# An eight-layer attention stack: fewer waits on TensorE, a floor on VectorE, a mask row from the host, and new turns

### Which function is being tuned?

```python
# x: 64 sequences of 64 rows of 128; each layer adds tanh(gate) * f(layernorm(x))
x = x + tanh(g_xattn[0]) * L0_xattn(ctx, ln(x), mask)   # 8-head attention with source and target masks
x = x + tanh(g_ffn[0])   * L0_ffn(ln(x))                # two layers of local attention and a gated block
x = x + tanh(g_xattn[1]) * L1_xattn(ln(x), ctx, lens)
x = x + tanh(g_ffn[1])   * L1_ffn(ln(x))                # top-2 experts
x = x + tanh(g_xattn[2]) * L2_xattn(ctx, ln(x), mask)
x = x + tanh(g_ffn[2])   * L2_ffn(ln(x))                # ternary weights
x = x + tanh(g_xattn[3]) * L3_xattn(ln(x), ctx)
x = x + tanh(g_ffn[3])   * L3_ffn(ln(x))                # ternary, convolution over rows

# L0_ffn, per layer: the floor that the change moves
def l2norm(t):
    return t / jnp.clip(jnp.linalg.norm(t, axis=-1, keepdims=True), 1e-12)
q, k, v = split(shift_token(x) @ wqkv)
q = l2norm(q) * q_scale; k = l2norm(k) * k_scale
# L0_xattn: the mask that the host lays out
tgt_trans = tgt_trans * tgt_mask[:, :, None]; src_trans = src_trans * src_mask[:, :, None]
```

### Which lines change?

TensorE no longer waits for stages that another of its waits implies. `take` is told the waits that come right behind it (`due`), and leaves out a bank's reader when a due wait on the same engine has a later turn, unless fillers stand between. GpSimd's turns are now followed like those of ScalarE and VectorE. All `settle` calls on TensorE are gone, and so are the waits for `l0f0_vs`, `l0f1_vs`, `l0a_vs`, `l3a_q` and `l3a_vs`. The floor of the squared norm was a Relu with a bias on ScalarE and a bias in the logarithm; now VectorE takes the maximum over pairs (sum, 1e-24). The mask row was a broadcast load of its own; now the host repeats it over 128 rows behind `head`, and it comes with the load `head1`. The first bias row is also laid out by the host, three times. ORDER, BANK_TABLE and WARM_TABLE are new (207 fillers before in the table, 204 after). The tables are cut here to a few lines.

```diff
 ORDER = {
     "pe": """
-        13001201321202311301210230023132013.01...23023213100212130312012310230210231310231023103010232022313
...
+        02132213213013020213212310310230201231.3.1..03002213123210120132302130132032101302321021301230303102
...
 WARM_TABLE = """
-means 6 0 0 0
-l0a_kv 0 4 0 0
...
-l1f_out 0 0 14 0
...
+means 1 0 0 0
+l0a_kv 14 0 0 0
...
+l0f0_v 12 0 0 14
...
-        head = sb("head", [P, sum(WIDTH.values()) + TILES * D])
+        head = sb("head", [P, sum(WIDTH.values()) + 2 * TILES * D])
-        den = sb("den", [P, TILES, 16])
+        den = sb("den", [P, TILES, 16, 2])
...
-            "first_bias": [(first_bias[:], d["bias"].rearrange("p j -> (p j)")[0:2 * D].partition_broadcast(3))],
+            "first_bias": [(first_bias[:], d["first_bias"])],
-            "masks": [(mask_row[:], d["mask_f"].partition_broadcast(P))],
...
-        FIRST = ("head0", "first_bias", "masks", "head1", "mask_rows", "bias")
+        FIRST = ("head0", "first_bias", "head1", "mask_rows", "bias")
...
-                    yield f"{n}_floor"
-                    tile(f"{n}_den")
-                    a.activation(den[:, s, :], den[:, s, :], ACT.Relu, bias=less_floor[:, 0:1]).then_inc(*done(f"{n}_floor"))
                     yield f"{n}_ln"
                     use(LN_SET)
                     tile(f"{n}_floor")
-                    a.activation(den[:, s, :], den[:, s, :], ACT.Ln, bias=floor[:, 0:1]).then_inc(*done(f"{n}_ln"))
+                    a.activation(rden[:, s, :], rden[:, s, :], ACT.Ln).then_inc(*done(f"{n}_ln"))
...
+            v.memset(den[:], 1e-24)
...
-                    v.tensor_reduce(den[:, s, :], wide_c[:, s, 0:2 * BANK].rearrange("p (g e) -> p g e", g=16),
+                    v.tensor_reduce(den[:, s, :, 0], wide_c[:, s, 0:2 * BANK].rearrange("p (g e) -> p g e", g=16),
                                     AX.X, ALU.add).then_inc(*done(f"{n}_den"))
+                    yield f"{n}_floor"
+                    tile(f"{n}_den")
+                    v.tensor_reduce(rden[:, s, :], den[:, s, :, :], AX.X, ALU.max).then_inc(*done(f"{n}_floor"))
...
-            past = {"act": -1, "dve": -1}
+            past = {"act": -1, "dve": -1, "pool": -1}
...
-                def take(name):
+                def take(name, *due):
 
 
                     bank, (_, n, readers) = bank_of(name, i), BANKS[name]
+                    fillers = WARM[name][i] if name in WARM else 0
+                    after = {PLACES[each][0]: places[PLACES[each][0]][each, i] for each in due
+                             if PLACES[each][0] in places} if not fillers else {}
                     for k in range(bank, bank + n):
                         for reader, of in held.get(k, ()):
-                            stage_of(reader, of)
+                            lane = PLACES[reader][0]
+                            if lane not in after or places[lane][reader, of] > after[lane]:
+                                stage_of(reader, of)
                         held[k] = [(reader, i) for reader in readers]
-                    for _ in range(WARM[name][i] if name in WARM else 0):
+                    for _ in range(fillers):
                         mm(ps_all[:, bank, 0:STILL], still[:, 0:P], still[:], start=True, stop=True)
...
                     yield f"{n}_pv"
-                    take(f"{n}_pv")
+                    take(f"{n}_pv", f"{n}_pts")
                     tile(f"{n}_pts")
-                    tile(f"{n}_vs")
-                    settle(pe, "pe_waits")
```

More of the change, by code:

```diff
@@ L67 @@
     "act": """
-        l0a_vs l0a_ht l0a_exp l0a_pts l0a_ots l0f0_hs l0f0_sq l0f0_vs l0f0_floor l0f0_ln l0f0_norm l0f0_qts l0f0_exp l0f0_pts l0f0_ots
-        l0f0_lts l0f0_bent l0f1_hs l0f1_sq l0f1_vs l0f1_floor l0f1_ln l0f1_norm l0f1_qts l0f1_exp l0f1_pts l0f1_ots l0f1_lts l0f1_bent
+        l0a_vs l0a_ht l0a_exp l0a_pts l0a_ots l0f0_hs l0f0_sq l0f0_vs l0f0_ln l0f0_norm l0f0_qts l0f0_exp l0f0_pts l0f0_ots
+        l0f0_lts l0f0_bent l0f1_hs l0f1_sq l0f1_vs l0f1_ln l0f1_norm l0f1_qts l0f1_exp l0f1_pts l0f1_ots l0f1_lts l0f1_bent
         l1a_ht l1f_ht l1f_tanh l1f_ots l2a_ht l2a_exp l2a_pts l2f_round l2f_qts l2f_bent l2g_round l2g_qts
@@ L78 @@
         l0a_st l0a_var l0a_y l0a_k l0a_qs l0a_max l0a_sub l0a_inv l0a_o l0a_x l0f_st l0f_var
-        l0f_y l0f0_den l0f0_turned l0f0_kn l0f0_max l0f0_sub l0f0_inv l0f0_o l0f0_y1 l0f0_st l0f0_var
-        l0f0_y l0f0_gated l0f0_x l0f1_den l0f1_turned l0f1_kn l0f1_max l0f1_sub l0f1_inv l0f1_o
+        l0f_y l0f0_den l0f0_floor l0f0_turned l0f0_kn l0f0_max l0f0_sub l0f0_inv l0f0_o l0f0_y1 l0f0_st l0f0_var
+        l0f0_y l0f0_gated l0f0_x l0f1_den l0f1_floor l0f1_turned l0f1_kn l0f1_max l0f1_sub l0f1_inv l0f1_o
         l0f1_y1 l0f1_st l0f1_var l0f1_y l0f1_gated l0f1_x l1a_st l1a_var l1a_y l1a_x l1f_st
@@ L129 @@
     "pe": """
-        13001201321202311301210230023132013.01...23023213100212130312012310230210312310231023103010232022313
-        3102012310312012310230210321303120323101213100220102132331103022303012231300223311020231301202131030
-        12023132131001212013301220133020320132132030223310210323
+        02132213213013020213212310310230201231.3.1..03002213123210120132302130132032101302321021301230303102
+        2013123210210323120310231032013230130210321312032131002201102233110023132010330202131321203021230121
@@ L133 @@
+        03313202011302132002130232120313103120321013030021231030
         """,
     "act": """
-        3.101022311021023032..103..1D01A23011212000D32132BC233031210A32C0123B302131..0120321.031111020002232
-        201233033312103201233021310203.231102101230123023130213002233110202103213012302313101002223133011120
-        13120023012302332103120301220332013210323
+        0212.31320123123010320..21D231B.3C.1B03212A133020001C2321103213003A.2D02131.23.02.101322230111303320
+        0102321103230103202313102031231202103120312013210330202131321321203012032010213313201200123211302032
@@ L138 @@
+        102330130210321120330102310231030
         """,
     "dve": """
[L140 to L143, removed]
@@ L144 @@
-        223333021233
+        .0232301.122.3112003213211033220011223322100331113300.22..010.13...32130201302.2.110.23231100233221.
+        20103.311332001.020133222010113213302030211022331100233222100311331322020023021333111310232313201021
+        2023202121321310121212303032310100102103023013130000323212120201212321323131313131303320201320221011
+        0203030302223120110010321330320103201012320131003300222222212132232113110311311301333232322000000000
+        11131312333000002130
         """,
@@ L146 @@
     "pool": """
-        31B02ADC102..3.1023D.A1.11000222333.CB1.02A3111000222333.1C023..D1B012302130230201123103231023
+        .B3D210213.C0.A2130BCD22213131300.0B..A213.CA0.D.221211333000.21302312301201302123102310302130
         """,
     "sp": """
-        ...............1...23.230011023
+        ...............1....23123001230
         """,
@@ L156 @@
 BANK_TABLE = """
-cum 1111 1 search
-plugs 4444 1 plug
-means 0000 1 centred
+cum 5555 1 search
+plugs 5555 1 plug
+means 5555 1 centred
 ternary_all 4444 1 steps
[L161 to L223, removed]
+l0a_kv 0213 1 l0a_k
+l0a_yt 1441 1 l0a_ht
+l0a_q 0554 1 l0a_qs
+l0a_sc 2264 2 l0a_sub
+l0a_pt 4110 1 l0a_pts
+l0a_pv 0466 2 l0a_o
+l0a_ot 5065 1 l0a_ots
+l0a_out 4617 1 l0a_x
+l0f0_yt 5546 1 l0f0_hs
+l0f0_qk 0206 2 l0f0_turned
+l0f0_v 5474 1 l0f0_vs
+l0f0_qkt 4660 2 l0f0_qts
+l0f0_sc 1422 2 l0f0_sub
+l0f0_pt 4666 1 l0f0_pts
+l0f0_pv 5605 2 l0f0_o
+l0f0_ot 0401 1 l0f0_ots
+l0f0_wo 4777 1 l0f0_y1
@@ new lines @@
+l0f0_sh 5405 1 l0f0_y
+l0f0_lt 2111 1 l0f0_lts
+l0f0_hid 6266 2 l0f0_gated
+l0f0_out 1444 1 l0f0_x
+l0f1_yt 0510 1 l0f1_hs
+l0f1_qk 2206 2 l0f1_turned
+l0f1_v 0451 1 l0f1_vs
+l0f1_qkt 5600 2 l0f1_qts
+l0f1_sc 2642 2 l0f1_sub
+l0f1_pt 6445 1 l0f1_pts
+l0f1_pv 1004 2 l0f1_o
+l0f1_ot 4772 1 l0f1_ots
+l0f1_wo 0460 1 l0f1_y1
+l0f1_sh 7701 1 l0f1_y
+l0f1_lt 2467 1 l0f1_lts
+l0f1_hid 0022 2 l0f1_gated
+l0f1_out 3314 1 l0f1_x
+l1a_yt 7772 1 l1a_ht
+l1a_out 3234 1 l1a_x
+l1f_yt 7770 1 l1f_ht
+l1f_lg 3042 1 l1f_o
@@ new lines @@
+l1f_ot 7377 1 l1f_ots
+l1f_out 3042 1 l1f_x
+l2a_yt 7774 1 l2a_ht
+l2a_sc 5041 2 l2a_sub
+l2a_pt 7077 1 l2a_pts
+l2a_pv 6340 1 l2a_o
+l2f_qt 3553 1 l2f_qts
+l2f_hid 4475 1 l2f_pre
+l2g_qt 5135 1 l2g_qts
+l2g_out 4223 1 l2g_x
+l3a_yt 2735 1 l3a_ht
+l3a_qkv 4600 2 l3a_part l3a_vs
+l3a0_sc 0426 2 l3a0_sub
+l3a1_sc 2204 2 l3a1_sub
+l3a0_pt 0022 2 l3a0_pts
+l3a0_pv 0767 1 l3a0_os
+l3a1_pt 5462 2 l3a1_pts
+l3a1_pv 3162 1 l3a1_os
+l3a_tt 6311 1 l3a_o
+l3a_ot 6265 1 l3a_ots
+l3a_out 5143 1 l3a_x
+l3f_qt 2222 1 l3f_qts
@@ L224 @@
+l3f_hid 5356 1 l3f_act
+l3g_qt 1122 1 l3g_qts
+l3g_out 2407 1 l3f_x
 """
 WARM_TABLE = """
-means 6 0 0 0
-l0a_kv 0 4 0 0
[L231 to L251, removed]
-l1f_out 0 0 14 0
-l2a_yt 4 0 0 0
@@ L254 @@
[L254 to L257, removed]
-l2g_out 0 0 0 2
[L259 to L266, removed]
+means 1 0 0 0
+l0a_kv 14 0 0 0
+l0a_yt 0 1 0 0
+l0a_q 0 1 4 0
+l0a_sc 1 3 2 3
+l0a_pt 0 0 2 1
```

(99 more changed lines are left out.)

### What did one profiled run look like?

One profiled execution on the slowest core, in us unless ns is written; L12 is line 12 of the kernel. 1 busy time (PEld: TensorE's weight loads), 2 busy tenths in 40 slices (PEclk: granted clock), 3 DMA queues, 4 the chain that ended last, 5 costly groups with the idle time before them and its releaser, 6 DMA issues.

```text
span 231.1 us, 5932 instructions; the slowest of 8 cores (226.7 to 231.1 us)
## 1 busy us (share of the span) xinstructions
PE 199.1 (86%) x2315; PEld 142.5 (62%) x2315; DVE 177.3 (77%) x505; ACT 128.4 (56%) x273; POOL 82.5 (36%) x152
## 2 busy tenths in 40 slices
PE   1088898689869999999799999998688989999995
PEld 0076585345658887655689889775465545785253
DVE  1346874899998762799987758889998999956863
ACT  2004658352856483776673632354698298884274
POOL 4044711179996240349912283420503100000100
PEclk9999999999999999999999999999999999999999
DMA  5992499000000000000000018903900000000001
GB/s 113 158 337 75 151 283 294 23 4 0 0 3 3 4 0 3 0 0 3 0 6 3 0 44 167 301 1 99 301 16 0 0 0 3 3 3 3 1 0 45
DMA packets 10468, 14.15 MB, mean 61 GB/s; under 512 B 5377, under 2 KB 7364, under 8 KB 10313
## 3 DMA queue, kind: packets, MB, share of 16 engines
q1 hardware_dynamic: 10009, 12.80, 20.1%
q10 hardware_dynamic: 432, 0.98, 1.7%
HBM read 13.50 MB, written 0.28 MB: 60 GB/s over the span
## 4 chain that ended last, share of the span: by engine, by line
PE 57%; DVE 21%; ACT 9%; DMA 5%; issue 5%; DVEq 1%; POOL 0%; ACTq 0%; POOLq 0%
PE ps_all L1474 8%; PE ps_all L1454 5%; PE ps_all L1824 5%; DMA source<-in_source 5%; PE ps_all L1622 4%; DVE wide_b L1222 3%; PE ps_all L1521 3%; PE ps_all L1548 3%; DVE wide_b L1216 3%; PE ps_all L1466 3%; DVE den L1205 3%; PE ps_all L1600 3%; PE ps_all L1631 2%; PE ps_all L1775 2%; PE ps_all L1509 2%
## 5 line engine op out<-in xcount | busy, mean ns | idle before, releaser
L602 POOL TENSOR_TENSOR rstd<-mv,minus_half 128x1 f32<-128x1 f32 x40 | 22.3, 559 | 108.9 <-DVE mv L1129 74.8
L1454 PE MATMUL ps_all<-still 128*128 128x256 bf16 x201 | 31.4, 276 | 2.6 <-DVE wide_b L1216 1.3
L602 POOL TENSOR_TENSOR wide_a<-wide_a,wide_b 128x512 f32<-128x512 f32 x16 | 21.4, 1354 | 13.1 <-DVE wide_b L1216 12.9
L1454 PEld LDWEIGHTS ps_all<-still 128*128 128x128 bf16 x201 | 18.9, 100 | 10.9 <-issue 2.6
L1151 DVE TENSOR_REDUCE mx<-ps_all 128x8 f32<-128x512 f32 (+1 forms) x24 | 20.6, 861 | 2.5 <-PE ps_all L1509 1.3
L841 ACT COPY wide_a<-ps_all 128x512 f32<-128x512 f32 (+1 forms) x24 | 17.0, 728 | 8.0 <-PE ps_all L1474 4.7
L1474 PE MATMUL ps_all<-ident,wide_b 128*128 128x128 f32 x128 | 18.9, 281 | 0.2 <-ACT wide_b L855 0.2
L855 ACT ACTIVATE wide_b<-wide_b 128x512 f32<-128x512 f32 (+1 forms) x20 | 14.4, 720 | 5.4 <-DVE wide_b L1154 5.2
L1474 PEld LDWEIGHTS ps_all<-ident,wide_b 128*128 128x128 f32 x128 | 13.9, 141 | 4.8 <-issue 2.8
L1622 PE MATMUL ps_all<-ht,w 128*128 128x128 f32 x96 | 16.6, 301 | 0.0
L841 ACT COPY wide_c<-ps_all 128x128 f32<-128x128 f32 (+2 forms) x24 | 11.7, 500 | 8.5 <-PE ps_all L1474 5.8
(11 more groups left out here) (252 smaller groups left out, 514.8 us busy)
## 6 DMA issues: line engine op xcount, KB each, us to landing
keep<-in_v SPq DMA_DIRECT2D x4, 512.0 KB, 6.0
w_qkv<-in_w_qkv SPq DMA_DIRECT2D x2, 768.0 KB, 10.0
w<-in_w SPq DMA_DIRECT2D x3, 384.0 KB, 11.1
k_three<-in_tern SPq DMA_DIRECT2D x1, 1024.0 KB, 6.0
k_three<-in_k SPq DMA_DIRECT2D x8, 128.0 KB, 6.1
keep<-in_k SPq DMA_DIRECT2D x1, 1024.0 KB, 9.1
source<-in_source ACTq DMA_DIRECT2D x2, 384.0 KB, 8.6
k_three<-in_conv_w SPq DMA_DIRECT2D x1, 768.0 KB, 11.1
```

What stands on the lines that cost most here:

```text
L602: return gp.tensor_tensor(o, a, b, op)
L1454: mm(ps_all[:, bank, 0:STILL], still[:, 0:P], still[:], start=True, stop=True)
```

### How long did it take before?

| | |
|---|---|
| median of 3 runs | 233.24 us |
| profiled execution: its time | 232.8 us |
| profiled execution: span of its slowest core | 231.1 us |
| spans of the 8 cores | 226.7 to 231.1 us |
| PE (TensorE matmul) busy | 199.1 us (86%), 2315 matmuls |
| DVE (VectorE) busy | 177.3 us (77%), 505 instructions |
| ACT (ScalarE) busy | 128.4 us (56%), 273 instructions |
| POOL (GpSimd) busy | 82.5 us (36%), 152 instructions |
| granted TensorE clock, all 40 slices | 0.9 or more of full speed |

### What did the forecast say?

TensorE was taken to bound the kernel from 80 to 120 us, VectorE nearly from 40 to 80 and 160 to 200 us. Sum: 233.2 - 1.5 (waits) - 0.4 (ScalarE) + 0.8 (floor) - 0.3 (mask row) = 231.8 us, range 227.8 to 236.0.

### Faster or slower?

The edit cost 2.1% of the run time.

The changed kernel takes 237.77 us (median of 4 runs, 237.03 to 238.53) beside 232.88 us for the kernel before (232.43 to 233.67): a ratio of 1.0207, interval 1.0157 to 1.0256. It is slower by about 4.9 us. Now and then an execution of a kernel on all 8 cores falls into a slower state, with some cores at a lower clock; the ratios here leave such executions out.

A forecast was written before the change was run, and what follows sets the result against it.

The forecast's parts named there:

- a new order has little to win and can lose a few us: New turns and banks, the largest unknown: TensorE idles only about 9 of 120 us; a worse order can lose a few us.
- the likeliest case: The sum of 231.8 us, without a term for turns and banks; faster by over 0.5% was given chance 0.51.
- its rival: New order fits true durations worse; VectorE-released gaps on TensorE of 3 to 4 us, 236 us; slower by over 0.5%: 0.27.
- three stretches that begin at 40 us: 40 to 80, 80 to 120 and 160 to 200 us: TensorE bounds the second, VectorE nearly bounds the others.
- Waits and increments on TensorE: In TensorE's instruction stream, not counted as busy; part of the 11 us issue share; removal gives 1 to 2 us back.
- the saved transfer: Mask row in the head's second load: same bytes, one issue saved ahead of the source tile, worth 0 to 0.5 us.
- The floor on VectorE: Eight small maxima at 200 ns, 1.6 us; about half in a VectorE-bound stretch, so 0.8 us lost.
- eight activations of 310 ns: Removed from ScalarE, 2.5 us; ScalarE is 56% busy and seldom sets the end, so at most 0.5 us gained.
- their number: 197 filler matmuls on the still tile take 30.4 us; table count 204 in place of 207 hardly moves that.

### Why was the prediction wrong?

**The outcome: slower, where 231.8 us and a gain was forecast.** The measured 237.77 us lies above the range of 227.8 to 236.0 us. The main cause is the new plan of turns, banks and fillers. With all of the new code and the old plan the kernel took 231.91 us; with the old code and the new plan it took 240.64 us, beside 233.58 us for the kernel before. The plan costs 6 to 7 us, the code gives back about 2.

**The step that failed: a new order has little to win and can lose a few us, and the likeliest case takes it as zero.** The prediction entered no term for the order in its sum, and named as its rival gaps that VectorE opens on TensorE, at 3 to 4 us. The size of a loss was seen roughly, its cause mostly not. It looked for the order's effect in three stretches that begin at 40 us, and misread even these: it put TensorE's idle time there at about 9 of 120 us, where the rows give 13.2 us (120 - 106.8).

The larger part lies ahead of them. TensorE stops at about 31 us, with no semaphore in the profile for it: 0.5 to 3.6 us on seven of eight cores, none on the eighth, which spans 229.1 us, as much as a core of the kernel before, while the slowest went to 235.3 us. The span of a core follows the time at which TensorE goes on there, from 30.58 us (229.1 us) to 33.66 us (235.3 us).

TensorE stops for its own instructions. A block of them lands just then, late, among weight loads that take 95% of the DMA engines' time. On each of the seven cores TensorE goes on 1.3 to 1.6 us after that landing, and in all profiled kernels together each of the 34 stops of 0.24 us or more at this place ended 1.1 to 1.6 us after it. In a kernel the stop is always ahead of the same instruction of TensorE. The new plan brings TensorE there early, at 30.5 us where it does not stop; with the new code and the old plan it comes there at 36.8 to 38.4 us, at least 2.0 us after the landing, and never stops. The kernel before stood close to the edge: four of its cores stop at such a place, between 34 and 40 us, for 0.38 to 1.25 us.

With the late weight loads held until 33 to 36 us and the experts' weights moved ahead, the block landed at 27.4 to 30.4 us in place of 28.9 to 32.3 us, only one core stopped for more than 0.41 us, and the kernel took 234.29 us, 3.5 us less. The same hold with the old plan, where the new code has no such stop, gave nothing (ratio 0.9961 in place of 0.9919). So the hold pays through what is special to the new plan. That the block's arrival ends the stop is read from these times; no run moves that block alone.

The Trainium skill, page "Runtime: NRT & Kernel Launch", section "Instruction fetch mechanics", says that an engine's sequencer refills its instructions in blocks of 16 KiB over a DMA queue of its own while it executes, and that the cost at a block's edge is mostly hidden. The trace agrees on the size: the packet is one of 0.02 MB. It differs on the cost: here it was hidden on one core of eight.

**The clock was not foreseen, and behind the longest stops it is a part of the price.** From 30 to 40 us the granted clock of the changed kernel is 0.83 on the three slowest cores, which had the longest stops, and 1.00 on the other five. Four matmuls behind the stop took 2.80 us at the lower level and 1.88 us at full speed. With the old code and the new plan two cores stopped equally long (1.75 and 1.76 us); the one whose clock fell behind that spans 238.5 us, the other 234.5 us. This is one pair of cores, not a run that changes the clock alone. A fall need not cost that much elsewhere: the new code with the old plan had a clock of 0.91 from 36 to 76 us on one core and was the fastest kernel of all. VectorE sets the pace in that stretch (35.47 of 40 us busy). Over the whole execution the mean filler took 291 ns in place of 276 ns, and from 12 us on 282 ns in place of 273 ns.

**Gaps on TensorE, the rival of the prediction, exist too, and are the smaller part.** With the loads held the kernel is still about 1.0% above the old plan with the same hold (234.29 and 232.13 us), and this is not the stop: with GpSimd's turns reordered as well, no core stopped for more than 0.25 us, and the time was the same, 234.32 us. In the changed kernel TensorE waits in the layer's transposes, 2.3 us for GpSimd and 1.3 us for ScalarE between 96 and 120 us on core 2, where the new code with the old plan had waits of 1.4, 0.6 and 0.2 us for VectorE. So the releasers there are not the one that the prediction named. Reordering GpSimd's turns alone left the 2.3 us as they were and took 1.3 us off the kernel, which its interval does not tell from nothing. Which turns or banks make up this remainder was not settled.

**Waits and increments on TensorE, forecast at 1 to 2 us back.** All code parts together gave 1.7 us (231.91 beside 233.58), forecast at 1.4 us, so their sum was right in size; how it divides is not shown. The runs do not part the dropped waits from the mask row. The transfer of the source tile on the chain took 10.88 us before and 8.78 us after on core 1. It varies from core to core, 7.4 to 10.9 us before; its median over the cores went from 9.6 us to 8.6 us with the new code and the old plan. That is more than the 0 to 0.5 us that was allowed for the saved transfer, so the dropped waits may have given less than forecast.

**The floor on VectorE, forecast at 200 ns each.** It took 179 ns, 1.4 us in all against 1.6 us. ScalarE lost its eight activations of 310 ns, as forecast, and with the floor as a maximum its logarithm went from 312 to 215 ns.

**The fillers: their number hardly matters, their places do.** The prediction looked at the number alone, 204 in place of 207. With the old table under the new turns the two faster executions took 243.62 and 244.32 us, about 6 us more than the changed kernel.

### What carries over to other kernels?

A new order of turns is a term of its own in the sum, to be tested alone: keep the code, put the old tables back, and the two effects part at once (0.992 and 1.031 here). When the cores of one launch drift apart, compare the fastest with the slowest at the first place where they differ. An engine that stops with no releaser on some cores only, under heavy loads, may be short of instructions: see whether it goes on a steady time after a packet of the kind "instruction", as it did here, and hold loads that are not needed yet as a cheap test. Look at the stretches ahead of those that the change is meant for. Filler matmuls belonged to one order here (the old table cost about 6 us under the new turns), so replan them with it.

### What was not expected of the hardware?

- TensorE stood still 0.5 to 3.6 us at the same instruction on seven cores and not at all on the eighth, with the DMA engines 95 to 98% taken by weight loads around it. On all seven it went on 1.3 to 1.6 us after a 0.02 MB packet of instructions had landed on queue q8.
- Where the granted clock fell right behind such a stop, the core was among the slowest of its kernel: cores 1, 2 and 4 of the changed kernel, cores 1, 2 and 6 with the old code and the new plan, cores 3 and 4 with GpSimd's turns reordered.
- In the kernel before, the clock row of core 1 says 1.00 from the first microsecond, but its first four source matmuls at 12.7 us took 1.20 us; in the changed kernel the same four took 0.71 us at 6.56 us and 1.22 us at 10.55 us, where its clock row says 0.55 (10 to 15 us). The clock's record of the kernel before begins only at 17.9 us there, so ahead of it the row may say 1.00 while the engine runs at the lower of its two levels, 1.2 GHz; the durations tell.
